# Making the one-hots of a graph layer one group ahead, and ranking left-over edges later in the group

## The diff under test

On VectorE, step `g` of a tile makes the one-hots of group `g + 1` instead of group `g`. The last step makes the next tile's row numbers (`own_rows`) and the one-hots of its group 0, which stood behind `rows_of_slots` before. On TensorE, `rank_left` of group 4 moves from directly behind the edge matmuls to behind the counts and the transposes of that group. No instruction is added or removed.

```diff
@@ TensorE, tile(t, first, second), inside for g in range(GROUPS)
                     if g < QUARTERS:
                         rank_quarter(t, g)
-                    if g == QUARTERS:
-                        rank_left(t)
                     if not first:
                         if g == 0:
                             turn_keys(t - 1)
...
                             turn_counts(t - 1, FLIP_AT[g])
                         elif not second:
                             turn_counts(t - 2, FLIP_LATER[g])
+                    if g == QUARTERS:
+                        rank_left(t)
@@ VectorE, tile(t, first, final)
                     take(t - 1)
                 hits(t)
                 for g in range(GROUPS):
-                    if g:
-                        one_hots(t, g)
+                    if g < GROUPS - 1:
+                        one_hots(t, g + 1)
+                    elif not final:
+                        own_rows(t + 1)
+                        one_hots(t + 1, 0)
                     if g == 0 and not first:
                         close(t - 1)
                     if 1 <= g <= QUARTERS:
...
                     if g == QUARTERS + 1:
                         columns(t)
                 rows_of_slots(t)
-                if not final:
-                    own_rows(t + 1)
-                    one_hots(t + 1, 0)
```

## The computation

```python
def _L0_gnn_ref(node_feat, W_emb, b_emb, bases, w_coe, self_loop, bn_gamma, ..., src, dst, etype):
    h = node_feat @ W_emb + b_emb
    norm = _edge_norm(etype, dst, h.dtype)
    for l in range(L):                                   # L = 2
        W = jnp.einsum('rb,bdf->rdf', w_coe[l], bases[l])
        T = jnp.einsum('nd,rdf->rnf', h, W)
        msg = T[etype, src] * norm
        agg = jax.ops.segment_sum(msg, dst, num_segments=N)
        h = agg + h @ self_loop[l]
        h = bn_gamma[l] * (h - bn_mean[l]) * jax.lax.rsqrt(bn_var[l] + BN_EPS) + bn_beta[l]
        h = jax.nn.relu(h)
    return h
...
x = _layernorm(x + _L0_gnn_ref(x, ...), axis=-1)
x = _layernorm(x + _L1_gnn_ref(x, src, dst), axis=-1)
x = _layernorm(x + _L2_gnn_ref(x, edge_index, ...), axis=-1)
x = _layernorm(x + _L3_gnn_ref(x, edge_attr_128, src, dst), axis=-1)
```

## Baseline

| | |
|---|---|
| time, median of 3 runs | 5401.07 us (5396.73 to 5407.59) |
| the profiled execution, its own time | 5402.11 us |
| its span in the profile | 5400.4 us |
| TensorE matmul (PE) busy | 4255.0 us, 79% |
| VectorE (DVE) busy | 3896.1 us, 72% |
| ScalarE (ACT) busy | 2159.3 us, 40% |
| GpSimd (POOL) busy | 2461.6 us, 46% |
| granted TensorE clock, mean | 0.886 |
| the gathers, L645 on POOL | x1715, 1684.9 us, 982 ns each; 696.5 us idle before them |
| the edge matmuls, L758 on PE | x3430, 1051.5 us, 464 ns each; 321.4 us idle before them |

### One profiled run, no edit

The page is one execution under the profiler, slowest core; times in us unless marked ns, Lnnn a source line. Parts: engine busy times, 40 slices in busy tenths (PEclk is TensorE's granted clock), DMA queues, the critical chain, the costliest instruction groups (busy, mean ns, idle before and its releaser), DMA issues. The chain is left out here.

```text
span 5400.4 us, 157686 instructions
## 1 busy us (share of the span) xinstructions
PE 4255.0 (79%) x54120; PEld 3217.5 (60%) x54121; DVE 3896.1 (72%) x8546; ACT 2159.3 (40%) x3589; POOL 2461.6 (46%) x2046
## 2 busy tenths in 40 slices
PE   5677877788777777774999999998955666666698
PEld 2355655566555555553666666664535666666687
DVE  5177777777877878787777777772068999999822
ACT  2223333333333333333666666660035555555500
POOL 0277777777777777771000000000006776676400
PEclk8898888888888888887999999999977888888899
DMA  5555555655655555563766666668924433343398
GB/s 219 171 168 174 175 175 178 181 175 177 180 179 174 175 173 178 172 180 130 243 229 225 225 226 223 220 205 288 298 93 149 154 143 143 148 153 128 118 298 274
DMA packets 643371, 1014.38 MB, mean 188 GB/s; under 512 B 146947, under 2 KB 525550, under 8 KB 624718
## 3 DMA queue, kind: packets, MB, share of 16 engines
q1 hardware_dynamic: 483910, 703.54, 39.6%
q10 hardware_dynamic: 102920, 194.09, 9.6%
q0 software_dynamic: 56448, 115.72, 8.7%
HBM read 731.91 MB, written 281.17 MB: 188 GB/s over the span
## 5 line engine op out<-in xcount | busy, mean ns | idle before, releaser
L645 POOL DMA_INDIRECT f_rows<-table,f_recs x1715 | 1684.9, 982 | 696.5 <-issue 650.8
L758 PE MATMUL f_acc<-f_rows,f_hot 128*128 128x264 f32 x3430 | 1051.5, 464 | 321.4 <-DVEq L961 151.2
L758 PEld LDWEIGHTS f_acc<-f_rows,f_hot 128*128 128x128 f32 x3430 | 755.4, 229 | 481.7 <-issue 168.0
L2117 PE MATMUL a_psum<-state_and_spare,a_weights 128*128 (+1 forms) x4802 | 654.7, 306 | 315.8 <-DVE a_weights L2250 190.1
L2067 POOL TENSOR_TENSOR a_weights<-a_powers,a_counts 128x896 f32<-128x896 f16 x245 | 711.5, 2908 | 320.3 <-ACT a_powers L2157 287.7
L2117 PEld LDWEIGHTS a_psum<-state_and_spare,a_weights 128*128 128x128 f32 x4802 | 643.7, 221 | 329.7 <-issue 224.5
L1266 ACT ACTIVATE g_grow<-g_gps 128x512 f16<-128x512 f32 x1225 | 667.3, 595 | 348.3 <-PE g_gps L1203 348.3
L1223 PE MATMUL g_zps<-g_ohot,g_grow 32*128 32x256 f16 x19992 | 656.9, 270 | 0.1
L1305 DVE TENSOR_SCALAR g_ohot<-count,slot_target 128x256 f16<-128x256 f16 x2499 | 530.5, 280 | 84.0 <-PE g_zps L1223 83.9
L1187 POOL DMA_INDIRECT g_grow<-high_low_rows,g_lcur x49 | 46.2, 943 | 1120.6 <-PE g_zps L1223 1001.2
L1223 PEld LDWEIGHTS g_zps<-g_ohot,g_grow 32*128 32x128 f16 x19992 | 458.6, 93 | 158.9 <-issue 109.1
(11 more groups left out here) (279 smaller groups left out, 5430.7 us busy)
## 6 DMA issues: line engine op xcount, KB each, us to landing
f_rows<-in_edge_attr SPq DMA_DIRECT2D x343, 320.0 KB, 3.2
g_srow<-slot_sources SPq DMA_DIRECT2D x245, 320.0 KB, 6.2
counts_by_destination_f<-f_counts_by_destination ACTq DMA_DIRECT2D x343, 224.0 KB, 3.5
g_counts_then_penalty<-counts_by_destination_f SPq DMA_DIRECT2D x49, 1568.0 KB
no_edge_penalty<-g_counts_then_penalty SPq DMA_DIRECT2D x49, 1568.0 KB
s_ring<-counts_by_destination_f SPq DMA_DIRECT2D x98, 784.0 KB
a_pen<-no_edge_penalty SPq DMA_DIRECT2D x49, 1568.0 KB, 9.9
a_counts<-counts_by_source_f SPq DMA_DIRECT2D x49, 1568.0 KB, 6.7
```

The costliest lines, as they stand in the source:

```text
L645: e.indirect_dma_start(out=rows[:, j, 0:D], out_offset=None, in_=k.table_d[0], in_offset=bass.IndirectOffsetOnAxis(ap=recs[:, j, 4:5].bitc ...
L758: m = e.matmul(acc[:, 0:GW], hot[:, j, :], rows[:, j, :], start=j == 0, stop=j == SLOTS - 1)
L2117: m = e.matmul(psum[:, 4 + i // 3, i % 3 * (D + 4):i % 3 * (D + 4) + D + 1], weights[:, j, i * P:(i + 1) * P], k.msg[:, bass.ds(hb * SEG + ...
```

## Expected

A VectorE-TensorE loop bounds the 46.6 us tile; up to 4.0 us of waits go, but GpSimd's 44.3 us floor allows 2.3 us. About three quarters, 1.7 x 48 = 82 us, gives 5401 - 82 = 5319 us, range 5280 to 5375 us.

## On the chip

New time over old: 0.9844, so faster.

The changed kernel takes 5320.4 us, the kernel before 5400.5 us beside it: 80.1 us less, ratio 0.9844 with a 95% interval of 0.9831 to 0.9857.

What follows compares the result with a forecast made beforehand.

Steps and rivals of the forecast that it cites:

- The bound before, a loop of VectorE and TensorE: 49-tile phase: neither engine alone bounds it; VectorE and TensorE, both about 80% busy, each wait for the other.
- VectorE's waits for ranks and counts: VectorE, 49-tile phase: 4.0 and 2.2 us a tile, 6.2 us together, would shrink as ranks and counts come sooner.
- The next floor, GpSimd: GpSimd issuing 35 gathers a tile: 44.3 us a tile, so at best 2.3 us less than 46.6 us.
- Why only part of the wait came back: TensorE: not all of 4.0 us returns; ranks share one bank, so it meets VectorE's read of the ranks instead.
- three quarters: 49-tile phase: expected share of the 2.3 us a tile possible at best, 1.7 us a tile or 82 us.
- The price of the removed wait: TensorE: its wait for one-hots, 2.7 us a tile, is removed by making them a group sooner.
- Ranking the left-over edges later: TensorE: ranking behind the counts removes most of the wait for the left-over flags, 1.3 us a tile.
- The wait for the accumulator's take: TensorE: 3.2 us a tile, stays in the main, as the slots' rows still stand ahead of the take.

## Afterwards

### Why the prediction was right in its time and wrong in parts of its reason

**The cause of the 80 us.** Making the one-hots one group ahead took away TensorE's wait in group 2 of each tile, 2.7 us, with the slow matmuls behind it, until GpSimd's issue of 35 gathers a tile held the phase. With the one-hots moved alone, and the left-over edges ranked where they were, the kernel took 5311.9 us (ratio 0.9838, 0.9821 to 0.9854): the whole gain. With the whole change a tile went from 46.32 to 44.67 us, and 1.65 x 48 = 79 us.

**The bound before, a loop of VectorE and TensorE: right in the main.** TensorE waited 52.5 us in 900 us for one-hots, and with seven gathers a tile left out it waited as much, 53.6 us. That the gathers cost nothing before was not so, as the last paragraph of this part says. VectorE's waits for ranks and counts, 4.0 and 2.2 us a tile before, shrank as forecast, to 2.1 and 1.3 us. The change is worth 80 us with all gathers and 142 us with 28 of them, real rows kept in the other slots (5330.8 to 5189.0 us).

**The next floor, GpSimd: right, and close in size.** The prediction read 44.3 us a tile from 79 gathers in 100 us. After the change GpSimd waited for no other engine between 600 and 1500 us, and its 35 gathers took 44.66 us, as long as a tile. With 28 gathers, real rows kept in the other slots, the changed kernel fell from 5320 to 5189 us and the tile to 41.85 us, so the gathers did bind. Not all of these 131 us need be the floor's, as the kernel before fell by 73 us from the same edit.

**Why only part of the wait came back: wrong.** The prediction took three quarters of what the floor allowed, because the ranks share one bank and TensorE would stand there instead. That wait came, 19.7 us in 900 us or 1.0 us a tile, and set nothing: it was twice as long, 39.9 us, in the run with 28 gathers, which had the tile of 41.85 us. What held the gain at 1.65 us a tile was the floor, whose 44.66 us are the tile's. The estimate of 1.7 us a tile agreed by luck: the floor lies 0.4 us above the reading of it and the tile before was 46.32 us from take to take, not 46.6, so the whole room was as large as the three quarters that were booked.

**The price of the removed wait: too low.** It was booked at 2.7 us for TensorE's standing. The trace shows more behind it: in a tile of the kernel before, after standing 2.69 us, TensorE ran at a granted clock of 0.50, its lower level of 1.2 GHz, and the ten matmuls of group 2 took 4.77 us instead of 2.44 us; the ranks behind them came late, and VectorE stood 2.93 us for them. Loop against loop, with 28 gathers in both kernels and real rows in the other slots, the change is worth 44.98 - 41.85 = 3.1 us a tile. The Trainium skill, "TensorE: Matmul & The Clock Gate", section "What's actually happening", says that the throttled clock is the default state and that activity releases it; the trace agrees, with 0.50 behind the 2.69 us and 1.00 in the next group.

**Ranking the left-over edges later: wrong.** It was booked with up to 1.3 us a tile. With it alone the kernel took 5405.9 us, a ratio of 1.0008 (0.9998 to 1.0018), and on top of the moved one-hots it gave nothing either (5320.4 us with it, 5311.9 us without). TensorE no longer stood for the flags (25.3 us in 900 us), but the counts that came first in its place stood for ScalarE's copies, 47.2 us instead of 18.4 us.

**The wait for the accumulator's take: wrong.** It was to stay. After the change it is not among TensorE's waits: TensorE stands for the first gathers of the tile instead, 113.7 us in 900 us, and the take is done by then. With 28 gathers it is back, at 70.6 us.

**What stays open.** With 28 instead of 35 gathers a tile the kernel before was expected to gain less than 0.5%, as TensorE hardly waited for them. It gained 73 us, with real rows in the other slots. Its tiles have two lengths, and the short ones rose from 21 to 39 of 48, with a granted clock of 0.91 instead of 0.86 between 600 and 1500 us. The DMA share there was 0.58 instead of 0.59. By what way the gathers reach TensorE's clock or its beat was not found, so GpSimd's slack before the change was no proof that the gathers cost nothing there.

### What to carry to other kernels

Where two engines run in fixed order and one stands for a small product of the other, make that product a step ahead; count for it the standing and the matmuls that run at half clock behind it. Before sizing the gain, find the engine that runs next to full in a stretch where nothing holds it: its pace, here 44.3 us read and 44.66 us met, is the gain's limit. An instruction that is moved behind others gains nothing if those have a wait of their own, as the counts had for ScalarE's copies.

### What the runs showed of the hardware that was not expected

A gather on GpSimd, 0.95 us as a rule, stretched to 2.07 us beside one VectorE instruction and not beside another of the same length. The timeline after the change:

```profile
1515.99 1.49 DVE L950 TENSOR_TENSOR f_put_row<-f_count_up,f_slot_row 128x1280 f16<-128x1280 f16 x1
...
1516.54 0.95 POOL L645 DMA_INDIRECT f_rows<-table,f_recs  x1 [0.31 <-issue]
...
1517.55 1.49 DVE L952 TENSOR_TENSOR f_put_row<-f_put_row,f_source 128x1280 f16<-128x1280 f16 x1
...
1517.79 2.07 POOL L645 DMA_INDIRECT f_rows<-table,f_recs  x1 [0.30 <-issue]
```

L950 reads one operand from PSUM (`count_up`), L952 reads both from SBUF. The Trainium skill, "SBUF — State Buffer", section "SBUF: two separate sides", says that VectorE and GpSimd share a pair of ports that the instruction that starts first holds to its end, and that a VectorE instruction with two SBUF inputs contends for it only with a GpSimd one that reads SBUF. The trace agrees, with 2.07 us beside L952 and 0.95 us beside L950. So does the whole run: of the 48 gathers that began beside L950 none took 1 us, of the 48 that began beside L952 45 took 1.39 to 2.22 us, 1.40 us as the median, and each of these ended 0.82 us behind L952's end. Eleven more stretched to some 1.25 us beside L1011, which reads one tensor and a column of scalars, so two tensors are not the only case; no run here changed the operands to try it. As the gathers set the tile now, that time lies on the path: with the one-hots moved alone 36 gathers instead of 57 took over 1.2 us, and a tile took 44.50 us instead of 44.67 us.

Zeros in a fifth of the gathered slots changed next to nothing. From take to take the kernel before took 44.98 us a tile with zeros and with real rows, the changed kernel 41.74 and 41.85 us. The medians lie 17 and 20 us apart all the same, and 10.4 and 6.3 us of that lie ahead of the first take, as the runs with real rows gather 35 in their first tile. So an experiment that leaves a load out is better compared tile by tile than by its whole time.
